# A routed attention block on one core: the expert mask read at the head of the slot, and two expert products moved to other PSUM banks

### What does this kernel compute?

```python
# pooled: tanh(x @ W1 + b1) @ v, masked softmax over the sequence, p @ x / cnt
logits = xn @ sn - jax.nn.sigmoid(gates)
gated = jax.nn.relu(logits)
mask = (gated > 0)            # the two best where none is positive
routing_weights = jax.nn.softmax(jnp.where(mask > 0, gated, NEG), axis=-1)
q = jnp.einsum('tc,ecd,te->td', x, q_proj, m)    # k and v likewise
scores = jnp.einsum('bqd,bkd->bqk', qh, kh) / sqrt(D)   # causal
attn_out = jnp.einsum('bqk,bkd->bqd', softmax(scores), vh)
final = jnp.einsum('td,edc,te->tc', attn_out, o_proj, m * routing_weights)
return x + final
```

### What was edited?

The mask of pair Q is waited for and loaded ahead of the transposes of x, instead of after the widening that comes just before product 0. Products 10 and 11 go to the two banks of ps_tall, products 12 to 15 to ps_qkv again, so that 12 and 13 wait for the takes of 8 and 9, and 10 and 11 wait for pool_split of the pair in F. From the third pair on the transposes of x wait for the takes of 10 and 11 instead of pool_split.

```diff
+        tall = [p[:].rearrange("p c s -> p (c s)")[:, 0:D3] for p in ps_tall]
+        narrow = [p[:, 0:D3] for p in ps_qkv]
+        product_banks = narrow * 5 + tall + narrow * 2
+        had_bank = [14, 15] + list(range(8)) + [None, None, 8, 9, 12, 13]
...
-                act.activation(qkv[:, Q.slot, t, :], ps_qkv[0][:, 0:D3], ACT.Copy,
+                act.activation(qkv[:, Q.slot, t, :], product_banks[t * E], ACT.Copy,
...
-                dve.scalar_tensor_tensor(out=qkv[:, Q.slot, t, :], in0=ps_qkv[i % 2][:, 0:D3],
+                dve.scalar_tensor_tensor(out=qkv[:, Q.slot, t, :], in0=product_banks[i],
...
             def transpose_x(F):
                 pe.wait_ge(x_in[F.slot], 16 * F.turn + 16)
                 for t in range(2):
-                    after(pe, pool_split[t], F.before)
+                    if isinstance(F.n, int) and F.n < 2:
+                        after(pe, pool_split[t], F.before)
+                    else:
+                        pe.wait_ge(taken[10 + t], F.before - 1)
...
-            def qkv_expert(Q, i, bits):
+            def qkv_expert(Q, F, i, bits):
...
-                if i >= 2:
-                    pe.wait_ge(taken[i - 2], Q.done)
-                else:
-                    after(pe, taken[i - 2], Q.before)
-                psum = ps_qkv[i % 2]
+                if i < 2:
+                    after(pe, taken[had_bank[i]], Q.before)
+                elif had_bank[i] is not None:
+                    pe.wait_ge(taken[had_bank[i]], Q.done)
+                elif F is not None:
+                    pe.wait_ge(pool_split[i % 2], F.done)
+                psum = product_banks[i]
...
                 if O is not None:
                     o_bits = pe.snap(bits_of[O.slot])
+                if Q is not None:
+                    q_bits = load_bits(Q)
                 run(transpose_x, F)
                 run(transpose_qk, A_)
                 run(widen_weights, O, 0, 0)
-                if Q is not None:
-                    q_bits = load_bits(Q)
                 q(0, 1)
```

More of the change, by code:

```diff
@@ L981, in qkv_expert @@
                     for c in range(NC):
-                        pe.matmul(psum[:, 0:D3], hi[:, c, :], w_hi[:, e, c, :], start=(c == 0), stop=False)
-                        pe.matmul(psum[:, 0:D3], hi[:, c, :], w_lo[:, e, c, :], start=False, stop=False)
-                        pe.matmul(psum[:, 0:D3], lo[:, c, :], w_hi[:, e, c, :], start=False, stop=(c == NC - 1))
+                        pe.matmul(psum, hi[:, c, :], w_hi[:, e, c, :], start=(c == 0), stop=False)
+                        pe.matmul(psum, hi[:, c, :], w_lo[:, e, c, :], start=False, stop=False)
+                        pe.matmul(psum, lo[:, c, :], w_hi[:, e, c, :], start=False, stop=(c == NC - 1))
                 pe.matmul(psum[:, 0:2], zeros16[:, 0:P], zeros16[:, 0:2], start=False, stop=True,
@@ L1058, in q @@
                     for i in numbers if Q is not None else ():
-                        qkv_expert(Q, i, q_bits)
+                        qkv_expert(Q, F, i, q_bits)
                 def o(*numbers):
```

### What does the profiler show before the change?

The page is one execution under the profiler, slowest core; times in us unless marked ns, Lnnn a source line. Parts: engine busy times, 40 slices in busy tenths (PEclk is TensorE's granted clock), DMA queues, the critical chain, the costliest instruction groups (busy, mean ns, idle before and its releaser), DMA issues.

```text
span 1336.0 us, 23958 instructions
## 1 busy us (share of the span) xinstructions
PE 1211.3 (91%) x8443; PEld 771.0 (58%) x8443; DVE 753.9 (56%) x2031; ACT 385.8 (29%) x943; POOL 111.9 (8%) x231
## 2 busy tenths in 40 slices
PE   3568999899999999989999999999999999989986
PEld 2335665555566655555656666566666666656653
DVE  4445565556556566565665566546554556565443
ACT  3222332223233223232333332213322223322111
POOL 3000000000000000000000000000000000000000
PEclk9768999998999999989999999999999999989998
DMA  5221011110011111110111111101111101110001
GB/s 159 85 97 34 1 49 48 49 44 29 32 39 47 47 47 47 47 39 20 44 47 47 39 47 47 47 14 41 39 47 47 43 12 47 39 47 31 32 17 48
DMA packets 42113, 59.51 MB, mean 45 GB/s; under 512 B 3680, under 2 KB 16480, under 8 KB 42080
## 3 DMA queue, kind: packets, MB, share of 16 engines
q1 hardware_dynamic: 42080, 59.05, 13.2%
HBM read 42.26 MB, written 16.78 MB: 44 GB/s over the span
## 4 chain that ended last, share of the span: by engine, by line
PE 83%; DVE 9%; issue 4%; ACT 2%; POOL 1%; DMA 0%; SPq 0%; DVEq 0%; POOLq 0%
PE ps_qkv L982 16%; PE ps_qkv L983 15%; PE ps_qkv L984 15%; PE ps_out L1047 8%; PE ps_wide L1047 7%; PE ps_tall L936 4%; PE ps_front L919 3%; DVE qkv L637 2%; PE ps_tall L908 2%; PE ps_wide L1027 2%; PE ps_attn L1014 1%; PE ps_attn L993 1%; DVE ao_e L702 1%; PE ps_attn L1000 1%; PE ps_front L947 1%
## 5 line engine op out<-in xcount | busy, mean ns | idle before, releaser
L637 DVE SCALAR_TENSOR_TENSOR qkv<-ps_qkv,mask_share,qkv 128x384 f32<-128x384 f32 x448 | 275.7, 615 | 352.3 <-PE ps_qkv L985 344.6
L982 PE MATMUL ps_qkv<-w_hi,pool_hl 128*128 128x384 f16 x1288 | 429.7, 334 | 39.4 <-DVE qkv L637 18.9
L983 PE MATMUL ps_qkv<-w_lo,pool_hl 128*128 128x384 f16 x1288 | 430.0, 334 | 0.0
L984 PE MATMUL ps_qkv<-w_hi,pool_hl 128*128 128x384 f16 x1288 | 429.8, 334 | 0.0
L982 PEld LDWEIGHTS ps_qkv<-w_hi,pool_hl 128*128 128x128 f16 x1288 | 127.9, 99 | 130.9 <-issue 59.6
L984 PEld LDWEIGHTS ps_qkv<-w_hi,pool_hl 128*128 128x128 f16 x1288 | 128.5, 100 | 88.6 <-issue 8.6
L983 PEld LDWEIGHTS ps_qkv<-w_lo,pool_hl 128*128 128x128 f16 x1288 | 128.1, 99 | 73.0 <-issue 6.6
L389 POOL TENSOR_TENSOR sq_half<-pool_sq 128x256 f32<-128x256 f32 x64 | 46.3, 724 | 836.8 <-ACT pool_sq L503 836.7
L507 ACT ACTIVATE ao_hi<-ao_e 128x1024 f16<-128x1024 f32 x64 | 67.6, 1057 | 154.3 <-DVE ao_e L702 154.3
L437 ACT ACTIVATE xT_hi<-ps_tall 128x512 f16<-128x512 f32 x64 | 35.0, 595 | 245.6 <-PE ps_tall L908 245.6
L985 PE MATMUL ps_qkv<-zeros 128*128 128x2 f16 x512 | 83.7, 169 | 22.1 <-DVE qkv L637 12.1
(11 more groups left out here) (171 smaller groups left out, 1655.8 us busy)
## 6 DMA issues: line engine op xcount, KB each, us to landing
x_sb<-in_x_dram SPq DMA_DIRECT2D x32, 512.0 KB, 3.6
xo_sb<-in_x_dram SPq DMA_DIRECT2D x32, 512.0 KB, 4.3
out_dram<-xo_sb SPq DMA_DIRECT2D x64, 256.0 KB, 2.0
w_raw<-in_L_ffn_q_proj_dram SPq DMA_DIRECT2D x8, 256.0 KB, 3.7
w_raw<-in_L_ffn_k_proj_dram SPq DMA_DIRECT2D x8, 256.0 KB, 4.2
w_raw<-in_L_ffn_v_proj_dram SPq DMA_DIRECT2D x8, 256.0 KB, 5.1
wo_raw<-in_L_ffn_o_proj_dram SPq DMA_DIRECT2D x8, 256.0 KB, 5.3
W_raw<-in_L_cond_W_dram SPq DMA_DIRECT2D x1, 256.0 KB, 2.8
```

Of the source, the lines that this page charges most:

```text
L637: dve.scalar_tensor_tensor(out=qkv[:, Q.slot, t, :], in0=ps_qkv[i % 2][:, 0:D3], scalar=mask_share[:, Q.slot, t, e:e + 1], in1=qkv[:, Q.sl ...
L982: pe.matmul(psum[:, 0:D3], hi[:, c, :], w_hi[:, e, c, :], start=(c == 0), stop=False)
L983: pe.matmul(psum[:, 0:D3], hi[:, c, :], w_lo[:, e, c, :], start=False, stop=False)
L984: pe.matmul(psum[:, 0:D3], lo[:, c, :], w_hi[:, e, c, :], start=False, stop=(c == NC - 1))
```

### How long did it take before?

| | before |
|---|---|
| median of 3 runs | 1338.4 us (1337.01 to 1342.64) |
| profiled execution, its own time | 1337.88 us |
| span of the profile | 1336.0 us |
| PE busy | 1211.3 us (91%) |
| DVE busy | 753.9 us (56%) |
| ACT busy | 385.8 us (29%) |
| mean granted clock of TensorE | 0.964 |
| chain that ended last | PE 83%, DVE 9%, issue 4% |

### What was expected?

TensorE, busy 91% of the span, was taken to bound the kernel, leaving only its idle time to win. 1338.4 - 7 (mask load) - 3 (banks) = 1328.4 us; predicted 1328.5 us, between 1322 and 1335.

### Faster or slower?

New time over old: 0.9827, so faster.

| | before | after |
|---|---|---|
| median | 1339.9 us (1337.0 to 1342.7, 6 runs) | 1316.1 us (1313.9 to 1321.1, 6 runs) |
| ratio, with its 95% interval | | 0.9827 (0.9802 to 0.9851) |
| profiled execution, its own time | 1337.9 us | 1317.1 us |
| span of the profile | 1336.0 us | 1315.2 us |
| mean granted clock in the profile | 0.964 | 0.976 |

The kernel is 23.8 us faster, more than twice the 10 us of the forecast and outside its range. First lines of the page of the kernel after: busy time and its share, then the granted clock in 40 slices, then the chain.

The account below looks back on a forecast made before the run.

Parts of the forecast that it names:

- the price of a gap: At each slot's head, before the first product: 0.32 us idle per gap, 29 gaps, 9.2 us over the run.
- the term for the load: At slot heads: loading the mask first hides most of each gap before the first product, 7 us of 9.2 gained.
- Hidden behind the old slot's matmuls: At the slot's head: the load is reached while the old slot's long matmuls still run, with the mask already written.
- Transposes that wait for a late mask: At the slot's head: the mask often isn't there and the transposes of x stand behind it, 0.3 us more per slot.
- The strongest way to the other side: In each of 32 slots: late mask costs 0.3 us more, no gap hidden, 1348 us; slower by over 0.5% had chance 0.05.
- The banks: Back half of the slot: products 10 to 13 no longer wait for a take two products back; 3 us including clock.
- a little clock: At the matmul after product 13's wait: it took 0.50 us where others take 0.33; included in the banks' 3 us.
- TensorE meets VectorE's chain again: At product 14 or the count: VectorE's chain from router's products to mask takes over 5 us whatever the bank.

### Why was the prediction wrong in size and right in direction?

**Main cause.** Right behind four short matmuls TensorE's queue waited for the mask, loaded it as one word in 300 ns and copied it, and TensorE had nothing to execute for much of that time. At the head of the slot the same steps run while the long matmuls of the previous slot still execute. That is worth 0.53 us in each slot on average: over 13 slots that ran at full clock in both kernels the time fell from 507.99 to 501.04 us. With the load moved alone the kernel took 1322.5 us against 1338.8, 16.3 of the 23.8 us (11 to 21 by the ratio's interval).

**The failed step: the price of a gap.** The mechanism was right, and the term for the load was sized wrong: 7 us forecast, 16.3 measured. The forecast took the idle time in the rows of PE, 29 gaps of 0.32 us, 9.2 us, and counted 7 us of it as gained. What a gap costs is the difference between the starts of the matmuls around it, with and without it: 0.74 against 0.23 us, 0.51 us, where the row said 0.35. About 0.06 us more came off between product 0's signal and the first real product. And slots in whose heads the timeline of PE prints no idle time at all gained too (0.27 us in the slot at 370 us, where 1.99 us from the first transpose to product 0 became 1.72). Thirty slots at 0.53 us are 16 us, not 7. The queue's own time says the same: from the wait of the widening to the first instruction of product 0 it took 0.77 us in the slot at 778 us before, and 0.13 in the same slot after; these 0.64 us are twice the 0.32 us that the forecast read as the gap.

**Hidden behind the old slot's matmuls: right.** The load at the head ran 0.6 to 2.6 us before the first transpose in nearly all slots. A second load of the same word at the old place, which no branch read before product 8, made the kernel 11 us slower again (1329.4 us, ratio 0.9909): the load costs there by itself. The branch over product 0 took 214 ns in the kernel before, where it reads the word just loaded, and 214 in this kernel, where it does not. So by the rows of the queue it is the load, the wait for the mask and the copy of the word that cost, and not a branch that waits for the word. Put in mid-slot behind output products, with a branch reading it at once, a second load cost about 1 us by the ratios, inside the uncertainty.

**Transposes that wait for a late mask: right as a risk, small.** It happens twice, in the two slots after the first, and TensorE stands 3.3 us there. Not all of it is lost, since TensorE used to wait behind the transposes instead: in the second of the two the wait is 1.7 us, and the stretch from the first transpose to product 0 fell from 2.77 to 1.34 us. The strongest way to the other side had it in all 32 slots; in the others the mask is written while output products still run.

**The banks: right in size when moved alone, the reason wrong.** Three microseconds were counted, for waits of product 13 that go and a little clock. With the banks moved alone the kernel took 1336.2 us against 1338.8, ratio 0.9979 (0.9960 to 0.9999). On top of the moved load they are worth more by the difference of the two ratios, 0.9827 against 0.9881, about 7 us, but the intervals allow from 1 to 13. And the waits for takes did not shrink, 31.0 us before and 32.0 after: what product 13 no longer waits, product 14 or the count of tokens waits instead, since VectorE's chain sets when they can start. That TensorE meets VectorE's chain again was forecast, though not that it gives everything back. What the banks do seem to change is the clock. Granted clock, mean over the runs: 0.965 before (13 runs), 0.968 with the load alone (4), 0.970 with the banks alone (10), 0.972 with both (6).

What that is worth can be estimated from runs of one and the same program, which differ in clock by chance. Over the 13 runs of the kernel before the time falls by 4 to 5 us for each 0.01 of clock (1344.6 us at 0.962, 1334.4 at 0.974), over 15 runs of the changed program, two builds with a load that was dropped included, by 7 (1325.7 us at 0.961, 1313.2 at 0.981). So the step from 0.965 to 0.972 is, as an estimate, 3 to 5 of the 23.8 us.

One place shows how the banks can act on it. At 321.7 us of the kernel before, TensorE falls to the low level, 1.2 GHz, in an output product, after idle times of 1.05 and 0.41 us and short matmuls between them. Then product 13 waits 0.97 us for a take, and all its 12 matmuls run at the low level too, from 324.13 to 327.94 us. In the changed kernel the clock falls at the same output product, but product 13 starts after 0.17 us of idle time, and the clock is back at 2.4 GHz within it; it runs from 319.08 to 322.03 us. The same place looks like the kernel before with the load alone moved (0.98 us waited, all 12 at the low level) and like the changed kernel with the banks alone moved (back within the product). But in the changed kernel 0.77 us is waited again before the next output product: from the signal ahead of product 13 to that output product it is 5.12 us before and 4.56 after.

**The parts do not simply add up.** Alone they give 16.3 and 2.6 us, together 23.8; with the intervals in mind the excess of some 5 us is not certain. One part of it is seen. In the profile of the banks alone the heads of nearly every second slot were 0.2 us longer than before, 2.6 us over slots 2 to 30: TensorE's queue has two more instructions of its own there, a wait and a register operation of some 0.13 us each, at a place where few matmuls are queued. With the load moved away the same banks lengthen these heads by 0.06 us only, 0.8 us in all (13.5 us off the heads in the changed kernel, 14.3 with the load alone). So 1.8 us of the banks' cost goes when the load goes. The rest of the excess stays open. That the clock rises because of the shorter wait at product 13 is read from one place in four kernels and from means whose ranges overlap (0.960 to 0.974 before, 0.965 to 0.978 with the banks alone), not tested by itself.

### What carries over to other kernels?

Load a register that steers branches early, at a point where the engine's queue has long work ahead of it, and ahead of any wait that empties the queue; the same load cost 0.36 us behind four short matmuls, 0.53 with its wait and the copy of the word, 0.45 with a single long matmul ahead of it, and 0.03 behind several long ones. Count every instruction that the queue carries out by itself at such a place, waits and register operations too: two more of them cost 0.2 us in the head of a slot. Price a gap on TensorE by the starts of the matmuls around it, or by the idle time of the weight loads, and not by the idle time in PE's rows. Where TensorE's clock has just fallen, a further wait of about a microsecond went with a longer stretch at the low level (a whole product of 12 matmuls instead of four to six of them, in two kernels against two). Taking such a wait away may pay even where the chain of another engine gives most of it back; here the gain is seen in one place and not tested by itself. And what the clock costs is read from runs of one program that differ in it, not from the time that was not granted: with the banks alone that time fell by 8 us and the kernel by 2.6.

### What did the runs show of the hardware?

- A load of one word from SBUF into a register of TensorE's queue takes 298 to 308 ns as a rule and up to 587 ns in some slots. In the slot at 778 us of the kernel before it ended near 779.6 us, and the next weight load started at 780.14 us, half a microsecond later; the queue copied the word and carried out a branch of 214 ns in between.
- A branch of TensorE's queue over a product took 207 to 220 ns where it skipped the product and 66 to 78 ns where it did not (product 0 in slots 16 to 28), and no longer right behind the load of a register: 214 ns in the kernel before, 207 in the changed one.
- TensorE's queue can run well ahead of the matmuls: 1.3 us, eight matmuls of 128x384, in the slot at 771 us of the kernel with the load alone, and there it had only waited for the mask (written by 770.1 us, loaded from 770.3 us).
- Two profiles of one and the same program can differ by a low-clock stretch here and there: slot 21 took 38.26 us in the changed kernel and 40.00 us in a run of the same program with the unread load dropped, while the slots around it agreed within 0.1 us.
